# Second layer's experts in a two-layer kernel: first product with copied matrices as TensorE's weights, four result buffers, gathers two rounds ahead

**Profiler page.** The page is one execution under the profiler, slowest core; times in us unless marked ns, Lnnn a source line. Parts: engine busy times, 40 slices in busy tenths (PEclk is TensorE's granted clock), DMA queues, the critical chain, the costliest instruction groups (busy, mean ns, idle before and its releaser), DMA issues. The chain is left out here.

```text
span 1274.1 us, 24920 instructions
## 1 busy us (share of the span) xinstructions
PE 1042.1 (82%) x7307; PEld 811.0 (64%) x7319; DVE 819.7 (64%) x1599; ACT 690.5 (54%) x1561; POOL 614.6 (48%) x922
## 2 busy tenths in 40 slices
PE   3999949999988888888888888870863899999980
PEld 2677623677867777888888877760642566666660
DVE  3687756223357999999999999980578233333335
ACT  2575414433138888888888888820662233333334
POOL 1000004000117999999999999940110455555550
PEclk9998879999999999999999999985785999999995
DMA  6000000866130000000000000006010111111116
GB/s 208 2 2 0 1 27 15 196 156 142 34 80 14 14 13 12 12 13 24 12 12 12 13 12 12 12 1 206 25 42 14 50 40 37 39 37 39 37 35 200
DMA packets 51614, 59.09 MB, mean 46 GB/s; under 512 B 5417, under 2 KB 45298, under 8 KB 50306
## 3 DMA queue, kind: packets, MB, share of 16 engines
q1 hardware_dynamic: 45794, 43.28, 12.8%
q0 software_dynamic: 4608, 9.45, 2.6%
q10 hardware_dynamic: 1168, 5.82, 1.3%
HBM read 49.32 MB, written 9.21 MB: 46 GB/s over the span
## 5 line engine op out<-in xcount | busy, mean ns | idle before, releaser
L1255 DVE TENSOR_TENSOR_SCAN s_hs<-s_dA,bank 128x1024 f32<-128x1024 f32 x128 | 291.7, 2279 | 9.2 <-PE bank L1653 8.2
L1514 POOL TENSOR_SCALAR s_dbuT<-s_dtuT,s_BT 128x256 f32<-128x256 f32 x512 | 241.0, 492 | 11.4 <-POOL s_bc L1450 5.4
L1373 ACT ACTIVATE s_dA<-s_dt,aneg 128x255 f32<-128x255 f32 x512 | 211.7, 494 | 0.2
L2287 PE MATMUL bank<-w,x_xT 128*128 x288 | 124.8, 556 | 18.2 <-ACT x_xT L2330 15.4
L1653 PE MATMUL bank<-const,s_dbuT 128*128 128x128 f32 x1024 | 135.0, 275 | 1.6 <-POOL s_dbuT L1514 1.6
L1266 DVE TENSOR_TENSOR s_hc<-s_hs,bank 128x1024 f32<-128x1024 f32 (+1 forms) x128 | 130.3, 1018 | 5.8 <-PE bank L1680 1.5
L1671 PE MATMUL bank<-const,s_hc 128*128 128x128 f32 x832 | 114.3, 276 | 21.1 <-DVE s_hc L1266 21.1
L2245 POOL DMA_INDIRECT x_xg<-hf_rows,x_src x72 | 69.7, 968 | 127.3 <-DVE x_src L2346 64.0
L2326 ACT ACTIVATE x_a<-bank 128x448 f32<-128x448 f32 x72 | 39.1, 544 | 157.8 <-PE bank L2287 153.0
L1653 PEld LDWEIGHTS bank<-const,s_dbuT 128*128 128x128 f32 x1024 | 115.8, 142 | 5.1 <-POOL s_dbuT L1514 2.6
L1671 PEld LDWEIGHTS bank<-const,s_hc 128*128 128x128 f32 x832 | 95.7, 142 | 24.8 <-DVE s_hc L1266 24.8
(11 more groups left out here) (304 smaller groups left out, 2133.8 us busy)
## 6 DMA issues: line engine op xcount, KB each, us to landing
xn<-prob_d SPq DMA_DIRECT2D x16, 512.0 KB, 8.5
s_Crow<-C_rows SPq DMA_DIRECT2D x48, 128.0 KB, 2.8
w<-in_w SPq DMA_DIRECT2D x16, 256.0 KB, 3.2
o_yr<-y_rows SPq DMA_DIRECT2D x8, 512.0 KB, 7.3
w<-in_w ACTq DMA_DIRECT2D x1, 3584.0 KB, 13.5
x_res<-in_x SPq DMA_DIRECT2D x4, 512.0 KB, 9.5
gate<-gates_d SPq DMA_DIRECT2D x2, 1024.0 KB, 5.7
spread<-place_d SPq DMA_DIRECT2D x8, 256.0 KB
```

What stands on the lines that cost most here:

```text
L1255: dve.tensor_tensor_scan(flat(hs[:, j % 2]), flat(dA[:, j % RING]), bDbu[j % 2], 0.0, ALU.mult, ALU.add).then_inc(S["scanned"], 1)
L1373: ins = act.activation(dA[:, j % RING, h, n, 1:], dt[:, k, h, 1:], ACT.Exp, scale=m.aneg[:, h, 2 * j + n:2 * j + n + 1])
L1514: ins = pool.tensor_scalar(dbuT[:, j % RING, c, n, :], dtuT[:, k, c, :], BT[:, k, c, 2 * j + n:2 * j + n + 1], 1.0, ALU.mult, ALU.mult)
L2287: mm = pe.matmul(ps[2 * k + i][:, 0:I1], xT[:, k, :], m.w13[:, bass.ds(e * 2 + i, 1), :].rearrange("p e i -> p (e i)"), start=True, stop=True)
```

**Starting point.**

- time, median of 3: 1278.16 us (1277.2 to 1278.21)
- the profiled execution: time, span: 1276.18 us, 1274.1 us
- tiles of the phase: 72
- PE busy in 1000 to 1200 us: 184.06 us
- ACT busy there: 70.41 us
- DVE busy there: 69.15 us
- POOL busy there: 112.76 us
- granted TensorE clock there, as a share of full speed: 1.00
- first product L2287, second product L2309, on PE, in the whole span: 124.8 us, 77.8 us

**Computes.**

```python
def _L1_ffn_ref(hidden_states, rms_weight, gate_w, w1, w2, w3):
    ...
    scores = jax.nn.softmax(logits.astype(jnp.float32), axis=-1)
    top_w, top_i = jax.lax.top_k(scores, TOP_K)
    top_w = top_w / jnp.sum(top_w, axis=-1, keepdims=True)
    hf = h.reshape(-1, H)
    ...
    a = jnp.einsum('th,eih->eti', hf, w1)
    g = jnp.einsum('th,eih->eti', hf, w3)
    eo = jnp.einsum('eti,ehi->eth', jax.nn.silu(a) * g, w2)
    out = jnp.einsum('eth,te->th', eo, cw)
    return hidden_states + out.reshape(B, S, H)
```

**Modification.** ScalarE copies the two matrices of a tile's expert, 128 x 896 fp32, from their place in SBUF (chosen by a register) to a fixed buffer `wl`, one per k. In the first product these are the weights now, in eight pieces of 112 columns, and `xT` with its 128 columns is the moving data. So a and g come out already turned, as 112 partitions by 512 (four pieces of 128 rows): SiLU and the multiplication write `hT` directly, and the four transpositions and the copy to `hT` are gone. A tile takes three steps on TensorE and not four, and SiLU and the product with g are released separately. The second product has two PSUM banks (5 and 6) and the row transposition two (4 and 7). There are four buffers for y and its row numbers instead of two. GpSimd issues the gather of round r + 2, not r + 3, before the scatter of round r.

```diff
@@ -2201,39 +2198,48 @@
         def sb(n, s, dt=F32):
             return ctx.enter_context(nc.sbuf_tensor("x_" + n, s, dt))
 
+        wl = sb("wl", [P, 2, 2 * I1])
         xT = sb("xT", [P, 2, P])
-        a = sb("a", [P, 2, I1])
-        h = sb("h", [P, 2, I1])
+        a = sb("a", [IC, 2, NIC * P])
         hT = sb("hT", [IC, 2, NIC, P])
-        y = (sb("y0", [P, D]), sb("y1", [P, D]))
+        y = [sb(f"y{q}", [P, D]) for q in range(4)]
         src = (sb("src0", [P, 1], U32), sb("src1", [P, 1], U32))
-        dst = (sb("dst0", [P, 1], U32), sb("dst1", [P, 1], U32))
+        dst = [sb(f"dst{q}", [P, 1], U32) for q in range(4)]
         xg = (sb("xg0", [P, D]), sb("xg1", [P, D]))
-        names = "src rows xT_ps xT ag_ps a h hT_ps hT y_ps y y_free dst sent".split()
+        names = "src rows xT_ps xT w a_ps g_ps a h y_ps y dst".split()
         S = {n: sem(n) for n in names}
-        FREE = "h hT y_ps hT_ps y y_free".split()
+        FREE = "h y_ps y".split()
+        sent, y_free = ([new(f"{n}{q}") for q in range(4)] for n in ("sent", "y_free"))
         ident = m.const[:, C_ID:C_ID + P]
         block = ctx.enter_context(nc.Block())
         R = MOE_TILES // 2
         assert R % 2 == 0
 
+        def tile(four, i):
+
+            return 2 * four + i // 2, i % 2, four + i // 4, i % 4
 
         def steps(eng, step):
 
-            step(None, (0, 0), None, None)
-            step((0, 0), (0, 1), None, None)
-            step((0, 1), (1, 0), (0, 0), None)
-            with eng.Fori(0, (R - 2) // 2, 1) as four:
-                for r in (2 * four, 2 * four + 1):
-                    step((r + 1, 0), (r + 1, 1), (r, 1), (r, 0))
-                    step((r + 1, 1), (r + 2, 0), (r + 1, 0), (r, 1))
-            step((R - 1, 0), (R - 1, 1), (R - 2, 1), (R - 2, 0))
-            step((R - 1, 1), None, (R - 1, 0), (R - 2, 1))
-            step(None, None, (R - 1, 1), (R - 1, 0))
-            step(None, None, None, (R - 1, 1))
+
+            step(None, tile(0, 0), None)
+            step(tile(0, 0), tile(0, 1), None)
+            step(tile(0, 1), tile(0, 2), tile(0, 0))
+            with eng.Fori(0, R // 2 - 1, 1) as four:
+                for i in range(4):
+                    step(tile(four, i + 2), tile(four, i + 3), tile(four, i + 1))
+            last = R // 2 - 1
+            step(tile(last, 2), tile(last, 3), tile(last, 1))
+            step(tile(last, 3), None, tile(last, 2))
+            step(None, None, tile(last, 3))
+
+        def expert(eng, r, k):
+            return eng.value_load(m.etile[0:1, bass.ds(2 * r + k, 1)], min_val=0, max_val=E1 - 1)
 
         @block.gpsimd
         def _(pool):
+            for q in range(4):
+                pool.sem_inc(y_free[q], 1)
             for n in FREE:
                 for k in range(2):
                     pool.sem_inc(S[n][k], 1)
@@ -2245,68 +2251,60 @@
                 pool.indirect_dma_start(xg[k][:], None, m.hf_rows[:, :],
                                         bass.IndirectOffsetOnAxis(ap=src[k][:, 0:1], axis=0)).then_inc(S["rows"][k], 16)
 
-            def send(r, k):
+            def send(r, k, q):
 
                 pool.wait_ge(S["y"][k], r + 2)
                 pause(pool, passed)
-                pool.indirect_dma_start(m.y_rows[:, :], bass.IndirectOffsetOnAxis(ap=dst[k][:, 0:1], axis=0),
-                                        y[k][:], None).then_inc(S["sent"][k], 16)
+                pool.indirect_dma_start(m.y_rows[:, :], bass.IndirectOffsetOnAxis(ap=dst[q][:, 0:1], axis=0),
+                                        y[q][:], None).then_inc(sent[q], 16)
 
             pool.wait_ge(m.rows_kept, 16 * PAIRS)
-            for r in range(3):
+            for r in range(2):
                 for k in range(2):
                     fetch(r, k)
-            with pool.Fori(0, R - 3, 1) as r:
-                for k in range(2):
-                    fetch(r + 3, k)
-                    send(r, k)
-            for r in range(R - 3, R):
-                for k in range(2):
-                    send(r, k)
+            with pool.Fori(0, R // 2 - 1, 1) as four:
+                for i in range(4):
+                    r, k, _, q = tile(four, i)
+                    fetch(r + 2, k)
+                    send(r, k, q)
+            for i in range(4):
+                r, k, _, q = tile(R // 2 - 1, i)
+                send(r, k, q)
 
         @block.sync
         def _(sp):
             sp.dma_start(m.gate_out[:], gate_rows(m, GB1)).then_inc(m.gate_here, 16)
-            with sp.Fori(0, R, 1) as r:
-                for k in range(2):
-                    sp.wait_ge(S["sent"][k], 16 * (r + 1))
-                    sp.sem_inc(S["y_free"][k], 1)
+            with sp.Fori(0, R // 2, 1) as c:
+                for q in range(4):
+                    sp.wait_ge(sent[q], 16 * (c + 1))
+                    sp.sem_inc(y_free[q], 1)
 
         @block.tensor
         def _(pe):
-            def expert(r, k):
-                return pe.value_load(m.etile[0:1, bass.ds(2 * r + k, 1)], min_val=0, max_val=E1 - 1)
-
-            def step(now, after, before, last):
+            def step(now, after, before):
+                if before is not None:
+                    e = expert(pe, *before[:2])
+                if after is not None:
+                    r, k, _, _ = after
+                    pe.wait_ge(S["rows"][k], 16 * (r + 1))
+                    pe.transpose(ps[4 + 3 * k][:, 0:P], xg[k][:], ident).then_inc(S["xT_ps"][k], 1)
                 if now is not None:
-                    r, k = now
-                    e = expert(r, k)
+                    r, k, _, _ = now
                     pe.wait_ge(S["xT"][k], r + 1)
+                    pe.wait_ge(S["w"][k], r + 1)
                     pe.wait_ge(S["h"][k], r + 1)
-                    for i in range(2):
-                        mm = pe.matmul(ps[2 * k + i][:, 0:I1], xT[:, k, :],
-                                       m.w13[:, bass.ds(e * 2 + i, 1), :].rearrange("p e i -> p (e i)"),
-                                       start=True, stop=True)
-                    mm.then_inc(S["ag_ps"][k], 1)
-                if last is not None:
-                    e = expert(*last)
-                if after is not None:
-                    r, k = after
-                    pe.wait_ge(S["rows"][k], 16 * (r + 1))
-                    pe.transpose(ps[4][:, 0:P], xg[k][:], ident).then_inc(S["xT_ps"][k], 1)
+                    for half, done in enumerate(("a_ps", "g_ps")):
+                        for i in range(NIC):
+                            mm = pe.matmul(ps[2 * k + half][0:IC, i * P:(i + 1) * P],
+                                           wl[:, k, half * I1 + i * IC:half * I1 + (i + 1) * IC], xT[:, k, :],
+                                           start=True, stop=True)
+                        mm.then_inc(S[done][k], 1)
                 if before is not None:
-                    r, k = before
+                    r, k, _, _ = before
                     pe.wait_ge(S["h"][k], r + 2)
-                    pe.wait_ge(S["hT"][k], r + 1)
+                    pe.wait_ge(S["y"][k], r + 1)
                     for i in range(NIC):
-                        mm = pe.transpose(ps[6 + k][0:IC, i * P:(i + 1) * P], h[:, k, i * IC:(i + 1) * IC], ident)
-                    mm.then_inc(S["hT_ps"][k], 1)
-                if last is not None:
-                    r, k = last
-                    pe.wait_ge(S["hT"][k], r + 2)
-                    pe.wait_ge(S["y"][1 - k], r + k + 1)
-                    for i in range(NIC):
-                        mm = pe.matmul(ps[5][:, 0:D], hT[:, k, i, :],
+                        mm = pe.matmul(ps[5 + k][:, 0:D], hT[:, k, i, :],
                                        m.w2d[:, bass.ds(e * NIC + i, 1), :].rearrange("p e d -> p (e d)"),
                                        start=(i == 0), stop=(i == NIC - 1))
                     mm.then_inc(S["y_ps"][k], 1)
@@ -2318,44 +2316,43 @@
         def _(act):
             act.preload_act_table_set("silu_and_others")
 
-            def step(now, after, before, last):
+            def step(now, after, before):
+                if after is not None:
+                    r, k, _, _ = after
+                    e = expert(act, r, k)
+                    act.wait_ge(S["xT_ps"][k], r + 1)
+                    act.activation(xT[:, k, :], ps[4 + 3 * k][:, 0:P], ACT.Copy).then_inc(S["xT"][k], 1)
+                    act.activation(wl[:, k, :], m.w13[:, bass.ds(2 * e, 2), :].rearrange("p e i -> p (e i)"),
+                                   ACT.Copy).then_inc(S["w"][k], 1)
                 if now is not None:
-                    r, k = now
-                    act.wait_ge(S["ag_ps"][k], r + 1)
+                    r, k, _, _ = now
+                    act.wait_ge(S["a_ps"][k], r + 1)
                     act.wait_ge(S["h"][k], r + 1)
-                    act.activation(a[:, k, :], ps[2 * k][:, 0:I1], ACT.Silu).then_inc(S["a"][k], 1)
-                if after is not None:
```

(32 more changed lines are left out.)

**Effect.** The edit cost 1.1% of the run time.

| | before | after |
|---|---|---|
| time, median of 10 executions each | 1278.12 us | 1294.26 us |
| ratio, with its 95% interval | 1 | 1.0113 (1.0089 to 1.0136) |
| span of the profiled execution | 1274.1 us | 1288.6 us |
| tiles in 1000 to 1200 us, by first-product records | 233 / 4 = 58.25 | 890 / 16 = 55.6 |
| us a tile there | 3.43 | 3.60 |

What follows compares the result with a forecast made beforehand. TensorE was taken to set the pace: a tile falls from 3.43 to 2.97 us, 0.46 times 72 or about 33 us, plus 1 to 2 us for one pipeline step fewer, giving 1244 us, range 1231 to 1259.

Steps and rivals of the forecast that it cites:

- 1.82 us for sixteen short passes: TensorE's first product: 16 passes with own weights at 0.114 us each, 0.22 us more than the 1.60 before.
- 1.04 us for the second product: TensorE's second product: about 1.04 us of a step, kept unchanged in the sum for the changed kernel.
- 0.11 for the row transposition: TensorE's row transposition: 0.11 us of a step, kept unchanged in the sum for the changed kernel.
- A step of 2.97 us: TensorE's time for a tile after the change: 1.82 + 0.11 + 1.04 us, against 3.43 us a tile before.
- The saving of work: On TensorE: four transpositions, 0.50 us a step, go away, while the first product takes 0.22 us more.
- the rival by which each takes its whole record of 275 ns: Passes with fresh weights don't overlap: first product 4.4 us, tile 5.55, kernel 1431 us; slower had chance 0.06.
- what becomes of the waits: TensorE's wait for xT, 0.2 us a tile, should go, as ScalarE copies xT ahead of the SiLU.
- 0.46 us a tile: Gain forecast in this phase, 3.43 - 2.97 us, which times 72 tiles gives about 33 us.
- about 2.6 us of work a tile: GpSimd, the next limit: without its 0.85 us a tile of waiting it could go at about 2.6 us, below 2.97.
- the upper end of its range: 1259 us for the kernel, if gathers or GpSimd's order hold tiles at 3.2 us.
- the 1.05 of the prediction: ScalarE's new copy of 896 columns: about 1.05 us, with all its work near 2 us a tile, off the path.

**Why the prediction was wrong.**

**The main cause.** GpSimd's indirect DMAs hold TensorE up while it works beside them: the signals that its matmuls are done reach the other engines late, and its passes pause at times (for 0.64 us within one first product). In the changed kernel 126 of 219 such signals came over 0.1 us late in 200 us, half of those by over 1.64 us. With the indirect DMAs replaced by plain ones of the same size from SyncE, in the same order (the choice of rows is left out), none of 287 was late and the kernel took 1228.56 us instead of 1294.26. With spare indirect gathers added to that, which no other engine waits for, it took 1300.98 us and 121 of 196 signals were late again. The kernel before the change suffers as well, but less: it took 1278.2 us, and 1249.12 with plain DMAs. So the change takes about 21 us away where nothing is held, and the holding costs it 66 us where it cost 29: that is the 16 us by which it is slower.

**The work of TensorE, point by point.** The prediction reckoned 1.82 us for sixteen short passes, from 0.114 us a pass in another layer; the changed kernel has 1.75 us in an undisturbed step, 0.109 a pass. It reckoned 1.04 us for the second product and 0.11 for the row transposition; the trace has 0.89 and 0.11. The 1.04 is no record of the rows it names; in the step before those rows it is the distance to the next first product, with some 0.15 us of waiting in it. A step of 2.97 us was forecast and 2.75 was measured, so the sum of the work was right to within about 0.2 us, on the careful side. The saving of work was reckoned too large, though: by its terms a step falls from 3.25 to 2.97 us, by 0.28; with plain DMAs in both kernels the median step falls from 2.945 to 2.751 us, by 0.19. Short passes with fresh weights did overlap; the rival by which each takes its whole record of 275 ns was wrong.

**The step that failed: what becomes of the waits.** Of the 0.46 us a tile that were forecast as gain, 0.18 were waits. The prediction let TensorE's waits vanish, because ScalarE now copies the rows early and GpSimd, with about 2.6 us of work a tile, is not the slowest engine. In fact TensorE's idle time rose from 0.27 to 0.60 us a tile: 19.8 us in 200 for gathered rows, 7.0 us for the product hT. Busy time fell by 3.16 - 2.99 = 0.17 us a tile and idle time rose by 0.33; the difference of 0.16 us times 72 tiles is 12 us, of the 14.5 us between the two profiled executions.

**GpSimd was counted as a queue and not as a disturbance.** That 2.6 us fit below 2.97 says that its own work would not pace the kernel. It says nothing of what an indirect DMA does to TensorE beside it. The sign of it was in the profile of before: in 22 of 58 steps of 1000 to 1200 us, and in every second one from 1038 to 1186, the SiLU began more than 1 us after the first product's records had ended, though it waited for nothing else, and those waits were taken for ScalarE's slowness. One such SiLU, whose first product has records from 1105.89 to 1107.66:

```profile
1108.74 0.54 ACT L2326 ACTIVATE x_a<-bank 128x448 f32<-128x448 f32 x1 [3.04 <-PE bank L2287]
```

ScalarE was idle for 3.04 us before it. The wait for xT behind it was only its consequence: with plain DMAs in the kernel before it fell from 11.9 to 1.1 us in 200, with ScalarE's order untouched.

**The order of the gathers.** Before a scatter, the change issues the gather for two rounds later, where it was three; so a gather stands behind the scatter of a tile that is two tiles younger than before, and a late signal on the way to that tile's y delays the rows of a coming tile. The prediction named gathers and GpSimd's order for the upper end of its range, at 3.2 us a tile; it was 3.60. With the three rounds put back, and nothing else, the kernel took 1282.61 us and the wait for rows fell to 2.4 us in 200, but the wait for xT was 22.0. So the shorter lead costs some 12 us beside late signals. It is no cost by itself: with plain DMAs and the two rounds TensorE had no wait for rows in 200 us.

**What was not the cause.** Without TensorE's register load and register addresses the kernel took 1288.67 us with as many late signals (137 of 213), not clearly different from the changed kernel. ScalarE's copy of the matrices takes 0.95 us a tile, as the 1.05 of the prediction allowed, and stayed in the kernel of 1228.56 us. Nor was it the clock: in this phase, 262.5 us long, TensorE's granted clock was 1.00 (2.4 GHz) in the changed kernel but for 3.4 us at 0.50, and 1.00 throughout in the kernel before.

**What stays open.** Why the changed order suffers 66 us and the old one 29 is shown only in part: 12 us of it lie in the lead of the gathers. That shorter passes or more signals a tile make the holding longer was not tried. Nor do the runs say through what GpSimd holds TensorE. Plain DMAs issued by GpSimd were not run, so whether it takes the indirect form or any DMA of GpSimd is open. What a gather and what a scatter contributes was not measured apart either.

**What to carry to other kernels.**

Where a semaphore's waiter starts well after the record of the matmul that releases it has ended, and nothing else keeps it, ask which other engine is at work at that time, before the idle time is put down to the waiter. An engine with time to spare can still set the pace by what it does to its neighbours; replacing its transfers by plain ones of the same size from another queue, and then adding idle copies of the old ones, tells a disturbance from a dependency. When a pipeline gets shorter, keep the lead of its transfers or measure it by itself: here the shorter lead cost 12 us beside late signals.

**What the runs showed of the hardware.**

Indirect DMAs of GpSimd hold back the signals of TensorE, and the traces show no such delay for ScalarE and VectorE: in 1000 to 1200 us of every kernel, their increments came within 0.02 us where the trace has the update, while those of TensorE came up to 3.65 us late in the changed kernel. When a hold ends, the late ones come in order, about 0.09 us apart for eight passes each. The ends lie at a typical distance from the start of an indirect DMA: in the changed kernel 45 of 58 groups of late signals, and with spare gathers 26 of 27, arrived 1.5 to 2.1 us after the start of one, whose row is 0.97 us long. By chance it would be about a third of them, as about a third of all moments in these stretches lie so.

On engines that share ports the Trainium skill ("SBUF — State Buffer", section "Who interferes with whom") says that "PE and ACT never wait on anyone". For ScalarE the traces agree: its copy of the matrices takes 947 ns on average beside indirect DMAs and 944 ns without them. For TensorE the measured times differ from what that sentence suggests, 0 of 287 signals late without indirect DMAs and 126 of 219 with them; the runs don't show whether the place of the conflict is a port of SBUF at all. The Trainium skill ("DMA: Bandwidth & Descriptors", section "SWDGE vs HWDGE vs iDMA") also says that GpSimd writes the descriptors of its DMAs in software, into rings in SBUF, and that DMAs issued from SyncE go another way. The traces fit that division, as the plain DMAs from SyncE held nothing up, but they don't show the descriptors themselves.

TensorE's fp32 passes with weights of 112 columns and 128 columns of data follow each other every 0.109 us with a weight load each, so sixteen of them take 1.75 us for 128 x 896 results. Passes of 448 columns follow each other every 0.376 us, so four take 1.50 us. Both come to about 0.85 ns a column (0.109 / 128 and 0.376 / 448) at the granted clock of 1.00, so the weight loads, whose records are 0.177 us long for the short passes, add next to nothing.
